# The two heads of a pair in turns, their score products side by side, output projections at the end

**Profile.** How to read it: one execution, slowest core, us unless ns; L and a number is a source line. 1 busy time by engine, 2 the same in 40 slices (tenths; PEclk the granted TensorE clock), 3 DMA queues, 4 the chain that set the end, 5 groups by cost and what they waited for, 6 DMA issues and landing times.

```text
span 2787.9 us, 38754 instructions
## 1 busy us (share of the span) xinstructions
PE 2349.1 (84%) x11640; PEld 1524.0 (55%) x11640; DVE 1596.7 (57%) x2929; ACT 1221.2 (44%) x2702; POOL 939.0 (34%) x581
## 2 busy tenths in 40 slices
PE   3257998979988899878989799888998899888985
PEld 1033556655565555655556555655556555665665
DVE  3954766447754576546754477555775467644332
ACT  2223654335633465335633356334663356424541
POOL 0320652017610384006620176102841057302501
PEclk8567979989989999889988999899998899999997
DMA  2000011311212111221112112121122211131123
GB/s 92 0 15 1 33 43 62 109 53 38 88 57 86 51 53 58 93 75 37 53 63 102 60 38 88 46 98 47 42 71 83 85 38 53 58 126 51 62 80 125
DMA packets 82452, 175.06 MB, mean 63 GB/s; under 512 B 11448, under 2 KB 42560, under 8 KB 81984
## 3 DMA queue, kind: packets, MB, share of 16 engines
q1 hardware_dynamic: 78144, 164.05, 16.9%
q0 software_dynamic: 4096, 8.40, 1.0%
HBM read 123.71 MB, written 15.14 MB: 50 GB/s over the span
## 4 chain that ended last, share of the span: by engine, by line
PE 66%; DVE 13%; issue 10%; ACT 5%; POOL 4%; DMA 2%; SPq 0%; DVEq 0%; POOLq 0%; ACTq 0%
PE G L871 9%; PE G L981 9%; PE G L958 8%; PE G L969 4%; PE FM L958 4%; PE G L882 3%; PE G L999 2%; DVE HS L1424 2%; PE G L949 2%; PE FM L694 2%; PE G L961 2%; PE FM L841 2%; POOL YG L1836 1%; PE FM L949 1%; POOL REG L1822 1%
## 5 line engine op out<-in xcount | busy, mean ns | idle before, releaser
L1808 POOL TENSOR_TENSOR Y<-Y,HC 128x1024 f32<-128x1024 f32 x128 | 301.1, 2352 | 319.4 <-DVE HC L1436 319.2
L981 PE MATMUL G<-REG 128*128 128x64 f32 x2560 | 385.3, 284 | 1.9
L1822 POOL TENSOR_TENSOR REG<-REG,cos_t 128x512 f32<-128x512 f32 x128 | 207.3, 1620 | 497.7 <-ACT REG L1221 497.5
L981 PEld LDWEIGHTS G<-REG 128*128 128x128 f32 x2560 | 350.4, 204 | 11.0 <-ACT REG L1241 5.6
L871 PEld LDWEIGHTS G<-XGT,MW 128*128 128x128 f32 x1920 | 302.3, 244 | 60.0 <-issue 60.0
L871 PE MATMUL G<-XGT,MW 128*128 128x128 f32 x1920 | 308.5, 329 | 18.5 <-DMA MW<-moe 18.4
L1241 ACT ACTIVATE REG<-G 128x128 f32<-128x128 f32 (+3 forms) x512 | 222.0, 434 | 230.2 <-PE G L969 224.4
L1424 DVE TENSOR_TENSOR_SCAN HS<-DA,D 128x1024 f32<-128x1024 f32 x128 | 314.0, 2453 | 1.3
L958 PE MATMUL G<-REG 64*128 64x256 f32 (+3 forms) x704 | 303.5, 512 | 7.7 <-ACT REG L1233 5.3
L969 PE MATMUL G<-ident,REG 128*128 128x128 f32 x1280 | 234.7, 282 | 7.8 <-ACT REG L1241 7.3
L1195 ACT ACTIVATE SL<-G 128x512 f32<-128x512 f32 x120 | 71.6, 597 | 382.8 <-PE G L871 382.8
(11 more groups left out here) (274 smaller groups left out, 3863.5 us busy)
## 6 DMA issues: line engine op xcount, KB each, us to landing
MW<-moe SPq DMA_DIRECT2D x120, 768.0 KB, 4.2
REG<-ROT SPq DMA_DIRECT2D x256, 128.0 KB, 2.0
EW<-experts SPq DMA_DIRECT2D x16, 514.5 KB, 4.2
XG<-x_rows SPq DMA_DIRECT2D x8, 960.0 KB, 5.5
y_rows<-YO SPq DMA_DIRECT2D x120, 64.0 KB, 1.5
X<-xT SPq DMA_DIRECT2D x8, 256.0 KB, 6.1
W<-weights SPq DMA_DIRECT2D x1, 2048.0 KB, 9.5
REG<-xT SPq DMA_DIRECT2D x8, 256.0 KB, 2.6
```

The source lines that it names most:

```text
L981: mm = pe.matmul(G[3][:, col:col + DK], PT[:, n % 2, c * P:(c + 1) * P], V[:, c, j * P + h * DK:j * P + (h + 1) * DK], start=c == 0, stop= ...
L1808: pool.tensor_tensor(Y[:, :, :], Y[:, :, :], HC[:, n % 2, :, :], ALU.add).then_inc(y_add.sem, 1)
L1822: pool.tensor_tensor(ROT, ROT, cos_t[:, :], ALU.mult).then_inc(rope_d.sem, 1)
```

**Timings so far.**

| of the profiled execution | |
|---|---|
| its time / its span | 2790.83 us / 2787.9 us |
| granted TensorE clock, mean | 0.886 |
| busy TensorE / weight loads | 2349.1 us (84%) / 1524.0 us (55%) |
| busy VectorE / ScalarE / GpSimd | 1596.7 us (57%) / 1221.2 us (44%) / 939.0 us (34%) |
| chain of waits: TensorE / VectorE / issue | 66% / 13% / 10% |
| chain of waits, score products (L958) | 8% (banks G) and 4% (bank FM) |

**Task.**

```python
xn = layernorm(x)
q, k = rope((xn @ wq.T + bq) ...), rope((xn @ wk.T + bk) ...)     # 16 heads of 64
scores = einsum('bhqd,bhkd->bhqk', q, k)                          # 512 x 512, causal
attn = softmax(where(causal, -inf, scores) / sqrt(64))
out = einsum('bhqk,bhkd->bhqd', attn, v)
x = x + out @ wo.T + bo + moe(xn)      # moe: 2 of 8 experts for each token
```

**Patch.** The order of the tiles in a pair becomes: row 0 of both heads, row 1 of both heads, and so on (`tile_of`). A step is the two tiles of one row. Their score products are issued one after the other, into two banks, ahead of both masks, two steps ahead. The ring has four banks; a projection, a turned output or turned rows borrow (`loan`) the bank that the step's first exponential has read, until the scores two steps on. Queries and keys are projected two pairs ahead; ScalarE writes them with their bias straight into the place where GpSimd rotates them. The turned outputs of pairs 0 to 6 are kept in weight tiles that are idle in this half, and projected after the last tile. Slot 2 of the expert weights is therefore loaded after the last output projection. The first part of the experts' row numbering moves ahead of the tiles.

```diff
-        RING = [G[0], G[1], FM]
-        PROJECT_AT = (0, 2)
+        RING = [G[1], G[0], FM, G[4]]
+        PROJECT_AT, OUT_STEP = (2, 3), 1
+        def tile_of(n):
+            return n % 2, n // 2 % TILES
+        for s_ in range(STEPS):
+            j_, t_ = s_ // TILES, s_ % TILES
+            if s_ < 2:
+                loan[s_] = (("proj", 2 + s_), (biased, 3 + s_))
+            if t_ in PROJECT_AT and j_ + 2 < PAIRS:
+                m_ = 2 * (j_ + 2) + PROJECT_AT.index(t_)
+                loan[s_] = (("proj", m_), (biased, m_ + 1))
+            if t_ == OUT_STEP and j_:
+                loan[s_] = (("out", j_ - 1), (ot_copy, j_))
...
-            def score(b, n):
+            def scores(b, s):
...
-                pe.matmul(bank[:, 0:width], QK[lo:lo + DK, j % 2, 0, t * P:(t + 1) * P],
-                          QK[lo:lo + DK, j % 2, 1, 0:width], start=True, stop=False)
-
-                pe.matmul(bank[:, t * P:width], ident_bf[:, :], causal_bf[:, :], start=False, stop=True).then_inc(sc_mm.sem, 1)
+                for h, bank in enumerate(banks):
+                    lo = h * DK
+                    pe.matmul(bank[:, 0:width], QK[lo:lo + DK, j % 2, 0, t * P:(t + 1) * P],
+                              QK[lo:lo + DK, j % 2, 1, 0:width], start=True, stop=False)
+                for bank in banks:
+                    pe.matmul(bank[:, t * P:width], ident_bf[:, :], causal_bf[:, :], start=False, stop=True).then_inc(sc_mm.sem, 1)
...
+                scores(b, 0)
+                scores(b, 1)
+                for s in range(STEPS):
+                    j, t_ = s // TILES, s % TILES
+                    key = loan[s][0] if s in loan else (None, None)
+                    if key[0] == "proj":
+                        project(b, key[1])
+                    elif key[0] == "out":
+                        turn_out(b, key[1])
...
+                    turn(b, 2 * s)
+                    if s:
+                        weigh_values(b, 2 * s - 1)
+                    if f is not None:
+                        if s % 2:
+                            front_c(f, s // 2, b)
+                        else:
+                            front_b(f, s // 2, b)
+                    turn(b, 2 * s + 1)
+                    if t_ == 0 and s + 2 < STEPS:
+                        scores(b, s + 2)
+                    weigh_values(b, 2 * s)
+                    if t_ and s + 2 < STEPS:
+                        scores(b, s + 2)
                 weigh_values(b, N_TILES - 1)
+                for j in range(PAIRS - 1):
+                    project_out(b, j)
                 turn_out(b, PAIRS - 1)
...
+                for s in range(STEPS):
+                    copy_turned(b, 2 * s)
+                    if f is not None and s % 2 == 0:
+                        front_step(f, s // 2, (1,))
+                    if s + 1 < STEPS:
+                        exponentials(b, 2 * s + 2)
+                    copy_turned(b, 2 * s + 1)
+                    key = loan[s][0] if s in loan else (None, None)
+                    if key[0] == "proj":
+                        add_bias(b, key[1])
+                    elif key[0] == "out":
+                        copy_out(b, key[1])
+                    elif key[0] == "turn":
+                        rows_turned(b, key[1])
+                    if s + 1 < STEPS:
+                        exponentials(b, 2 * s + 3)
+                    if f is not None and s % 2 and s // 2 + 1 < STATES:
+                        front_step(f, s // 2 + 1, (0,))
...
+                for s in range(STEPS):
+                    if s + 1 < STEPS:
+                        largest(b, 2 * s + 2)
+                        largest(b, 2 * s + 3)
+                    if t_ == 0 and j:
+                        divide(b, j - 1)
+                    if key[0] == "proj":
+                        rotate(b, key[1])
...
+                    if f is not None:
+                        if s % 2:
+                            front_step(f, s // 2, 2)
+                        else:
+                            front_step(f, s // 2, 0)
+                            front_step(f, s // 2, 1)
```

More of the change, by code:

```diff
@@ L445, in build @@
         PER_PAIR = 2 * TILES
-        AHEAD = 3
-        RING = [G[0], G[1], FM]
-        V_BANK = [G[2], G[3], G[0], FM]
-        OUT_AT = 2
-        PROJECT_AT = (0, 2)
-        RANK_AT, PLACE_AT, NUMBER_AT, RETURN_AT = 3, 6, 19, 20
+        STEPS = N_TILES // 2
+        RING = [G[1], G[0], FM, G[4]]
+        V_BANK = [G[2], G[3], FM, G[0]]
+        PROJECT_AT, OUT_STEP = (2, 3), 1
+        PLACE_AT, NUMBER_AT, RETURN_STEP = 2, 9, 8
         GATHER_AT, ADD_AT, WEIGH_AT, SCATTER_AT = (1, 4, 5, 6, 9, 12, 13, 14), 17, 15, (20, 21, 22, 25, 28, 29, 30, 33)
@@ L453, in build @@
         STORE_AFTER, ROWS_AFTER = 9, 11
-        TURN_AT = (46, 48, 50, 52)
-        turn_free = {}
-        ring_bank, ring_free = {}, {}
[L457 to L479, removed]
@@ L480, in build, with column @@
-        note_use(("out", PAIRS - 1), (ot_copy, PAIRS))
+        TURN_STEPS = (24, 26, 27, 28)
+        def tile_of(n):
+            return n % 2, n // 2 % TILES
+        def column(n):
+            h, t = tile_of(n)
+            return h * TILES + t
+        loan = {}
+        for s_ in range(STEPS):
[7 more added lines that the diff above has]
+                loan[s_] = (("out", j_ - 1), (ot_copy, j_))
+            if s_ == RETURN_STEP:
+                loan[s_] = (("return", 0), (out_d, 0))
+            if s_ in TURN_STEPS and s_ not in loan:
+                g_ = TURN_STEPS.index(s_)
+                loan[s_] = (("turn", g_), (xt_copy, g_ + 1))
@@ new lines, in build @@
+        ring_bank, ring_free = {}, {}
+        for n_ in range(N_TILES):
+            ring_bank["score", n_] = RING[n_ % 4]
+            ring_free["score", n_] = [(p_exp, n_ - 3)] if n_ >= 4 else [[(biased, 1)], [], [], [(biased, 2)]][n_]
+            if n_ >= 4 and n_ % 2 == 0 and n_ // 2 - 2 in loan:
+                ring_free["score", n_] = [loan[n_ // 2 - 2][1]]
+        for s_, (key, freed) in loan.items():
+            ring_bank[key], ring_free[key] = RING[2 * s_ % 4], [(p_exp, 2 * s_ + 1)]
@@ new lines, in build, with ot_slot @@
+        for m_ in range(2):
+            ring_bank["proj", m_], ring_free["proj", m_] = RING[(0, 3)[m_]], []
+        ring_bank["out", PAIRS - 1], ring_free["out", PAIRS - 1] = RING[0], [(p_exp, N_TILES - 3)]
+        assert len(set(k for k, _ in loan.values())) == len(loan)
+        assert all(("turn", g_) in ring_bank for g_ in range(TURNS)) and all(("proj", m_) in ring_bank for m_ in range(2 * PAIRS))
+        def ot_slot(j):
+            if j < 4:
+                return EW[:, :, :].rearrange("p k c -> p (k c)")[:, j * S:(j + 1) * S]
+            if j < 7:
+                return MW[:, SLOTS - 1, (j - 4) * S:(j - 3) * S]
+            return OT
@@ L574, in phase_1 @@
                 if t is not None:
+                    sp.wait_ge(wo_mm.sem, wo_mm.at(t))
+                    sp.sem_inc(sp_passed, 1)
+                    load_tile(t, SLOTS - 1)
                     store_tile(t, 0)
@@ L598, in swap_pairs @@
             def swap_pairs(b, m):
-                if m:
-                    sp.wait_ge(rope_d.sem, rope_d.at(b, 2 * m))
+                if m >= 2:
+                    sp.wait_ge(rope_d.sem, rope_d.at(b, 2 * m - 2))
                     sp.sem_inc(sp_passed, 1)
@@ L614, in phase_2 @@
                         load_rows(b)
-                for i in range(SLOTS):
+                for i in range(SLOTS - 1):
                     load_tile(b, i)
@@ L893, in rank @@
             def rank(b):
+                pe.wait_ge(v_copy.sem, v_copy.at(b, 6))
                 pe.wait_ge(pick_d.sem, pick_d.at(b))
@@ L921, in values_in @@
                         pe.wait_ge(v_copy.sem, v_copy.at(b, n + 1 - len(V_BANK)))
-                    elif n == 2:
-                        pe.wait_ge(biased.sem, biased.at(b, 1))
+                    elif n == 3:
+                        pe.wait_ge(gt_d.sem, gt_d.at(b, 1))
                     t, c = n // 2, n % 2
@@ L936, in take @@
             def take(b, key):
[L938 to L942, removed]
+                for of, k in ring_free[key]:
+                    if of is out_d:
+                        pe.wait_ge(out_d.sem, out_d.at(b - 1))
+                    else:
+                        pe.wait_ge(of.sem, of.at(b, k))
                 return ring_bank[key]
@@ L948, in project @@
                 bank = take(b, ("proj", m))
+                if m == 1:
+                    pe.wait_ge(yo_copy.sem, yo_copy.at(b - 1))
                 pe.matmul(bank[:, :], w(name, j * P), XN2[:, :], start=True, stop=True).then_inc(pj_mm.sem, 1)
-            def score(b, n):
-                j, i = n // PER_PAIR, n % PER_PAIR
-                t, lo = i % TILES, (i // TILES) * DK
+            def scores(b, s):
+                j, t = s // TILES, s % TILES
                 width = (t + 1) * P
-                bank = take(b, ("score", n))
-                if i == 0:
```

(131 more changed lines are left out.)

31 lines of the change are left out of this document (13 added, 18 removed).

**Predicted.** The prediction took TensorE to bound the attention half, with VectorE next. From 2773 us it subtracted 81 us for side-by-side score products and 32 us for the rotation: 2660 us, range 2540 to 2785 with 8 chances in 10.

**Effect.** The kernel now needs 4.1% more time.

The changed kernel takes 2898.01 us (2878.05 to 2906.34, ten runs), the kernel before 2777.78 us over ten runs. The ratio taken over the runs is 1.041, with a 95% interval from 1.037 to 1.045. It is slower, and above the range that was given.

The account below looks back on a forecast made before the run.

Parts of the forecast that it names:

- TensorE sets the pace in the attention half: Attention half: TensorE busy 57.96 of 58.00 us, one pair of heads in 18.06 us; VectorE, 13.9 us a pair, next limit.
- take back part: Attention half: VectorE, ScalarE and the order of the work reduce the 1.7 us hidden to 1.26 us a pair.
- the sum: Whole kernel: 2773 us less 81 us for score products and 32 us for the rotation gives 2660 us.
- Side by side hides a quarter of the score products: Score products: first head's second pass runs beside second head's first, hiding 1.7 us a pair; 81 us counted over 64 pairs.
- The rotation no longer holds the scores: Scores in each attention half: projections lead by two pairs, so no immediate wait for GpSimd's rotation; 4 us a half, 32 us.
- Output projections are only moved: Output projections of the attention half: only their place changes; no gain or loss was counted.
- The other side: Whole kernel slower by over 1%, chance 0.18; strongest way: score banks lent out return late, 230 us, ending at 2890 us.
- The strongest way to slower: Lent score banks: scores wait for VectorE, then ScalarE, 1.2 us in 24 of 32 steps of 8 halves, 230 us; 2890 us.

**Why the prediction was wrong.**

**The main cause.** The change lends score banks to other work, and ScalarE empties the bank of a turned output too late. In seven of the 32 steps of an attention half TensorE stands still, for 2.2 us on average and up to 4.7 (124.2 us in 56 waits), and part of what follows runs at 1.2 instead of 2.4 GHz. With only the copy of the turned output moved ahead of an exponential in ScalarE's order, the kernel took 2784.92 us, 1.0007 times the kernel before (0.9972 to 1.0041): 113 of the 120 us lost were that wait and what hung on it. A second cost is the return of the expert rows, which comes earlier in TensorE's order than GpSimd's sum is ready: with that return alone moved from step 8 to step 12 of the half, the kernel took 2843.31 us, 55 us less. With both moves it took 2743.78 us, 0.9847 times before.

**TensorE sets the pace in the attention half: right for the kernel before, and the step that failed is that it would still do so after.** The forecast took work off the bounding engine and let VectorE, ScalarE and the order of the work "take back part": from 1.7 us hidden it counted 1.26 us a pair of heads as gain, which leaves 0.44 us for what they take back. Measured, the waits for copies and biases alone grew by 195.2 us, 3.05 us for each of the 64 pairs, and the wait for the expert rows, which the sum did not have, by 61.4 us. TensorE's work did fall, by 155.1 us in all, but two pairs in the middle of a half took 21.6 and 22.1 us instead of 18.06. VectorE's busy time was the wrong thing to hold against it: 13.9 us of 18.06 left room in the sum, but the order of its instructions did not. A scan of 2.94 us in front of two maxima was enough to hold an exponential, the copy behind it, a bank and then TensorE.

**Side by side hides a quarter of the score products, 1.7 us a pair: right in kind, too small.** It was thought that only the first head's second pass could run beside the second head's first. In the chain of waits (start, duration, engine, tile, line) the four widths of 128, 256, 384 and 512 columns took, for one head, before:

```profile
1361.72 0.42 PE G L958 x2
...
1363.91 0.63 PE FM L958 x2
...
1366.12 0.84 PE G L958 x2
...
1368.13 1.05 PE FM L958 x2
```

After, for both heads together, at the same full clock:

```profile
1418.96 0.49 PE G L988 x4
...
1423.69 0.48 PE FM L988
1424.18 0.21 PE FM L988
...
1425.89 0.85 PE G L988 x4
```

```profile
1370.88 0.69 PE FM L988
...
1371.58 0.42 PE FM L988
```

Twice 2.94 us is 5.88 us before; 0.49 + 0.69 + 0.85 + 1.11 = 3.14 us after. That hides 2.74 us a pair, 175 us over 64 pairs, nearly half, where 1.7 us were forecast. Over the whole run the time in which any score product runs fell by 185.7 us, from 432.8 to 247.1. The products of the two heads start together, pass by pass (both first passes at 1411.21 in one step, the second ones at 1412.22 and 1412.23). The Trainium skill ("TensorE: Matmul & The Clock Gate", Measured speedup vs the span model) puts the span of products packed side by side into the array at that of one product and about 4 ns more for each further one; its measured rows are for tiles of 32. This trace agrees, to the 0.01 us that its rows resolve, for two fp32 products of 64 rows: at 384 columns both heads took 0.85 us, one head 0.84 us before. With the products put back in turn, in the new order, the kernel took 3189.25 us, 291 us more, part of it by a lower clock. The gain that was forecast was there, and larger; the rest of the rebuilt order cost more than it brought.

**The rotation no longer holds the scores, 32 us: the gain did not come.** The scores' waits for the projections' biases were 24.7 us in six waits before, less than the 32 us that were to be gained. They rose to 95.7 us in 112 waits: a projection now borrows a score bank, and the scores wait until ScalarE has emptied it. Even with the two moves above these waits are 146.8 us, and there VectorE, whose product comes before the bias, waits 31.3 us for the swapping transfer of the rotation and 31.0 us for GpSimd's sum. That removing these waits would make the kernel faster was not tried.

**Output projections are only moved: not settled.** Seven of them stand as one block of 6.06 us in the chain at the end of a half; before, each stood between the tiles with 0.86 us, so the work is the same. Cut to one column (which leaves out their part of the result), they gave back 8 us of the 36 us or so (4.5 us in each of 8 halves); a longer pause and a lower clock followed. What the block costs there stays open.

**The other side was named, and weighed too low.** The strongest way to slower was that lent banks come back late, at 1.2 us in 24 of 32 steps, 2890 us; measured were 2898.01 us. It had the right mechanism, and its 230 us of waiting came out at 219.9: about 2.2 us at each of 56 turned outputs and 0.9 us at each of 112 projections. That the time came out so near is partly luck: TensorE's work fell by 155.1 us where the sum had 113 us of gains, and 61 us for the expert rows were not seen. The timelines of ScalarE and VectorE around one lent bank, written out before, would have shown the order: the copy is queued behind an exponential whose maximum stands behind a scan.

**What to carry to other kernels.**

When a buffer of the bounding engine is lent to other work, follow the one instruction that empties it through its engine's queue: everything queued ahead of it, and whatever those wait for, is now on the critical path. Move that instruction to the front of its step before anything else; here one line was worth 113 us. Busy shares do not show this, since an engine at three quarters of its time can still answer too late once in every round.

**What the runs showed that was not expected.**

- Two fp32 products over 64 partitions each, in different halves of the array, take little more time than one: 0.85 us for both heads at 384 columns, 0.84 us for one before.
- A standstill of 3.48 us was followed by 5.20 us at a granted clock of 0.50, so a wait on this engine can cost more than its length: with the waits for copies gone, the same work of TensorE took 2148.2 instead of 2194.0 us.
- Less work can leave the time where it was: with the projections at one column, the block ended 4.5 us sooner, but the work after the pause that followed ran at a clock of 0.72 instead of 1.00.
- VectorE's scan of the same size took 2.29 to 3.78 us in these attention halves (2.94 and 3.78 us in the two timelines above, 2.29 us at 1418.32 in the first); in the first of them GpSimd was at work through most of it. What lengthens it was not tried.
